# Initial message pass of a graph network: weighting moved to GpSimd, transposing copy moved to ScalarE, and edge attributes read from the sorted rows

## The diff under test

- GpSimd does the multiplication by the score and the addition of the gated features, both edge-major, in place; VectorE no longer does either.
- ScalarE turns the sum to feature-major order for the long scan; it no longer copies attributes and destinations, and the two dense tables and their stores are gone.
- The scan of the per-source rows and the long scan have coefficients of their own in PSUM; VectorE takes the long scan of a tile after the score of the next one. Row tiles have three buffers instead of two.
- The layers load 41 floats out of each 172-float row, attributes and destination together, in place of two dense loads.

```diff
-    ea = [sb(f"ea{h}", [P, TC, RBF]) for h in range(2)]
-    di = [sb(f"di{h}", [P, TC], I32) for h in range(2)]
+    ea = [sb(f"ea{h}", [P, TC, C_SRC]) for h in range(2)]
...
+            er3 = [*er, sb("er2", [P, TC, WROW], F32, ctx)[:, :, :]]
...
+            @block.gpsimd
+            def _(pool):
+                def weigh(t):
+
+                    prod = pf_all[:, t.h, :].rearrange("p (t f) -> p t f", f=H)
+                    pool.wait_ge(sc_ok[t.h], t.n + 1)
+                    nc.gpsimd.tensor_tensor(
+                        prod, er3[t.b][:, :, C_HC:C_G], sc[t.h][:, :].unsqueeze(2).broadcast_to([P, TC, H]), ALU.mult
+                    ).then_inc(t1_ok[t.h], 1)
+                    pool.wait_ge(t1_ok[t.h], t.n)
+                    nc.gpsimd.tensor_tensor(prod, prod, er3[t.b][:, :, C_G:WROW], ALU.add).then_inc(t2_ok[t.h], 1)
+                    pool.wait_ge(t2_ok[t.h], t.n)
+                    nc.gpsimd.sem_inc(er_used[t.b], 1)
...
             @block.scalar
             def _(act):
-                def keep(i, h):
...
-                    nc.scalar.copy(di[h][:, :], er[h][:, :, C_DST].bitcast(I32))
-                    nc.scalar.copy(ea[h][:, :, :], er[h][:, :, 0:RBF]).then_inc(ea_ready[h], 1)
-                    act.wait_ge(ea_ready[h], n + 1)
-                    act.dma_start(ea_v[:, bass.ds(k * TC, TC), :], ea[h][:, :, :]).then_inc(ea_sent[h], 16)
-                    act.dma_start(dst_v[:, bass.ds(k * TC, TC)], di[h][:, :]).then_inc(ea_sent[h], 16)
...
+                def turn(t):
+
+                    act.wait_ge(t2_ok[t.h], t.n)
+                    act.wait_ge(so_ready[t.h], t.n)
+                    nc.scalar.copy(v[t.h][:, 0:H, 1:TC + 1],
+                                   pf_all[:, t.h, :].rearrange("p (t f) -> p f t", f=H)).then_inc(v_in[t.h], 1)
...
+                with act.Fori(0, LOOPS) as i:
+                    for j in range(SIX):
+                        t1, t2 = (Tile(i, x) if x < SIX else Tile(i + 1, x - SIX) for x in (j + 1, j + 2))
+                        spread_q(t2)
+                        spread_v(t1)
+                        store(Tile(i, j))
+                        turn(t1)
...
             @block.vector
...
-                    c.link(nc.vector.tensor_tensor(
-                        prod, row[:, :, C_HC:C_G], sc[h][:, :].unsqueeze(2).broadcast_to([P, TC, H]), ALU.mult))
...
-                    nc.vector.tensor_tensor(
-                        v[h][:, 0:H, 1:TC + 1], prod.rearrange("p t f -> p f t"),
-                        row[:, :, C_G:WROW].rearrange("p t f -> p f t"), ALU.add).then_inc(er_used[h], 1)
...
+                    for j in range(1, SIX + 1):
+                        now, ahead = (Tile(i, x) if x < SIX else Tile(i + 1, x - SIX) for x in (j, j + 1))
+                        queries(c, now)
+                        flags_of(c, ahead)
+                        scores(c, now)
+                        sums(c, Tile(i, j - 1))
...
     def edge_pass(kind, run):
...
-        rows_v = (bydst if kind == "nbr" else ea_s).rearrange("(p t) f -> p t f", p=P)
+        rows_v = (bydst if kind == "nbr" else wide[:, 0:C_SRC]).rearrange("(p t) f -> p t f", p=P)
...
-                            sp.dma_start(di[h][:, :], dst_v[:, bass.ds(k * TC, TC)]).then_inc(m["row_landed"][h], 16)
...
-                                idx = di[h][:, t:t + 1]
+                                idx = ea[h][:, t, C_DST:C_DST + 1].bitcast(I32)
```

More of the change, by code:

```diff
@@ L99, in build @@
         wide = nc.dram_tensor("edge_rows_by_src", (S, WROW), F32, kind="Internal").ap()
-        ea_s = nc.dram_tensor("edge_attr_by_src", (S, RBF), F32, kind="Internal").ap()
-        dst_s = nc.dram_tensor("dst_by_src", (S, 1), I32, kind="Internal").ap()
         bydst = nc.dram_tensor("edges_by_dst", (S, 2), I32, kind="Internal").ap()
@@ L1092, in build @@
         held.close()
-        passes(nc, a, root, sb, sem, cleared, two, psum, bank, (wide, ea_s, dst_s, bydst, fill, state, nodes, qnodes),
+        passes(nc, a, root, sb, sem, cleared, two, psum, bank, (wide, bydst, fill, state, nodes, qnodes),
                (iota_f, pidx, ident, ones, count, first_i[0], last_i))
@@ L1108, in passes @@
 def passes(nc, a, root, sb, sem, cleared, two, psum, bank, tabs, cst):
-    wide, ea_s, dst_s, bydst, fill, state, nodes, qnodes = tabs
+    wide, bydst, fill, state, nodes, qnodes = tabs
     iota_f, pidx, ident, ones, count, first_i, last_i = cst
@@ L1237, in init_pass, with ring @@
             used = []
-            def two_(name):
-                used.extend(sem(f"{name}{h}_in", sems_ctx) for h in range(2))
-                return used[-2:]
+            def ring(name, k):
+                used.extend(sem(f"{name}{h}_in", sems_ctx) for h in range(k))
+                return used[-k:]
             clear_ctx.callback(cleared, used)
[L1244 to L1248, removed]
+            er_in, er_used, flags_ready = (ring(n, 3) for n in ("er_in", "er_used", "flags_ready"))
+            fill_in, qi_ready, sc_ok, t1_ok, t2_ok, v_in, cv_ready, v_done, so_ready, so_sent = (
+                ring(n, 2) for n in ("fill_in", "qi_ready", "sc_ok", "t1_ok", "t2_ok", "v_in", "cv_ready", "v_done",
+                                     "so_ready", "so_sent"))
+            cq_ready, q_done, chain, hold = (ring(n, 1)[0] for n in ("cq_ready", "q_done", "chain", "hold"))
+            er3 = [*er, sb("er2", [P, TC, WROW], F32, ctx)[:, :, :]]
+            k13 = [*k1, sb("k12", [P, TC + 1], F32, ctx)]
+            CQW, CVW = GF * (TC + 1), (H + 1) * (TC + 1)
+            cq = psum[:, 0:CQW].rearrange("p (f t) -> p f t", f=GF)
+            cv = [psum[:, b * 512:b * 512 + CVW].rearrange("p (f t) -> p f t", f=H + 1) for b in (2, 5)]
             er_v = wide.rearrange("(p t) f -> p t f", p=P)
@@ L1251, in init_pass, with __init__ @@
             state_v = state[0:S, :].rearrange("(p t) f -> p t f", p=P)
-            ea_v = ea_s.rearrange("(p t) f -> p t f", p=P)
-            dst_v = dst_s.rearrange("(p t) o -> p (t o)", p=P)
+            SIX = 6
+            LOOPS = (NT - 2) // SIX
+            assert SIX * LOOPS + 2 == NT
+            class Tile:
+                def __init__(self, i, j):
+                    self.k = SIX * i + j
+                    self.h, self.b = j % 2, j % 3
+                    self.n = (SIX // 2) * i + j // 2 + 1
+                    self.m = (SIX // 3) * i + j // 3 + 1
             block = ctx.enter_context(nc.Block())
@@ L1257, in _, with load @@
             def _(sp):
[L1258 to L1266, removed]
+                def load(t):
+                    sp.wait_ge(er_used[t.b], t.m)
+                    sp.dma_start(er3[t.b], er_v[:, bass.ds(t.k * TC, TC), :]).then_inc(er_in[t.b], 16)
+                    sp.wait_ge(qi_ready[t.h], t.n)
+                    sp.dma_start(pf_all[:, 2 + t.h, :], fill_v[:, bass.ds(t.k * (TC * H), TC * H)]
+                                 ).then_inc(fill_in[t.h], 16)
@@ new lines, in _ @@
+                with sp.Fori(0, LOOPS) as i:
+                    for j in range(SIX):
+                        load(Tile(i, j))
+                for j in range(2):
+                    load(Tile(LOOPS, j))
+            @block.gpsimd
[10 more added lines that the diff above has]
+                    nc.gpsimd.sem_inc(er_used[t.b], 1)
+                with pool.Fori(0, LOOPS) as i:
+                    for j in range(SIX):
+                        weigh(Tile(i, j))
+                for j in range(2):
+                    weigh(Tile(LOOPS, j))
@@ L1268, in _ @@
             @block.scalar
             def _(act):
-                def keep(i, h):
-                    n, k = i + 1, 2 * i + h
-                    act.wait_ge(er_in[h], 16 * n)
-                    act.wait_ge(ea_sent[h], 32 * n)
-                    nc.scalar.copy(di[h][:, :], er[h][:, :, C_DST].bitcast(I32))
-                    nc.scalar.copy(ea[h][:, :, :], er[h][:, :, 0:RBF]).then_inc(ea_ready[h], 1)
-                    act.wait_ge(ea_ready[h], n + 1)
-                    act.dma_start(ea_v[:, bass.ds(k * TC, TC), :], ea[h][:, :, :]).then_inc(ea_sent[h], 16)
-                    act.dma_start(dst_v[:, bass.ds(k * TC, TC)], di[h][:, :]).then_inc(ea_sent[h], 16)
@@ new lines, in spread_v, with spread_q @@
+                def spread_v(t):
+                    act.wait_ge(flags_ready[t.b], t.m)
+                    act.wait_ge(v_done[t.h], t.n)
+                    nc.scalar.sem_inc(hold, 1)
+                    nc.scalar.copy(cv[t.h], flags(t.k, 1).unsqueeze(1).broadcast_to([P, H + 1, TC + 1])
+                                   ).then_inc(cv_ready[t.h], 1)
+                def spread_q(t):
+                    act.wait_ge(flags_ready[t.b], t.m)
+                    act.wait_ge(q_done, t.k + 1)
+                    nc.scalar.sem_inc(hold, 1)
+                    nc.scalar.copy(cq, flags(t.k, 1).unsqueeze(1).broadcast_to([P, GF, TC + 1])
+                                   ).then_inc(cq_ready, 1)
+                    act.wait_ge(fill_in[t.h], 16 * t.n)
```

(111 more changed lines are left out.)

## The program it belongs to

```python
gate = jax.nn.silu(edge_attr @ F1W + F1b) @ F2W + F2b
gate = gate + (ei * (ej @ adapt)).sum(-1, keepdims=True)   # ei = emb[z[src]], ej = emb[z[dst]]
msg = gate * h[dst] * (cw * mj)[:, None]                   # mj = node_mult[dst]
agg = jax.ops.segment_sum(msg, src, num_segments=N)        # initial pass
tot = jnp.clip(jax.ops.segment_sum(mj, src, num_segments=N), 1e-08, None)
h = _ln(h + agg / tot[:, None], gn, bn)
for i in range(4):                                         # layers
    score = (qi * kj).sum(-1) + 0.1 * (edge_attr * qi[:, :RBF]).sum(-1) + logm[dst]
    ...                                                    # softmax over the edges of a source
    aggi = jax.ops.segment_sum(alpha[:, None] * m, src, num_segments=N)
    z = jnp.concatenate([h, aggi], axis=-1) @ Wu[i]
    h = _ln(h + leaky(z), go[i], bo[i])
```

## The kernel as it stood

| | before |
|---|---|
| time, median of 3 | 14509.68 us (14502.36 to 14515.4) |
| profiled execution | 14514.83 us, span 14513.0 us |
| VectorE busy over the span | 7046.7 us (49%) |
| ScalarE busy | 4610.7 us (32%) |
| GpSimd busy | 9727.0 us (67%) |
| DMA, mean | 101 GB/s |
| initial pass, row loads | first issued at 2835.2 us, last at about 3620 us |

### Profiler output for the unedited kernel

One profiled execution on the slowest core, in us unless ns is written; L12 is line 12 of the kernel. 1 busy time (PEld: TensorE's weight loads), 2 busy tenths in 40 slices (PEclk: granted clock), 3 DMA queues, 4 the chain that ended last, 5 costly groups with the idle time before them and its releaser, 6 DMA issues. The chain is left out here.

```text
span 14513.0 us, 87092 instructions
## 1 busy us (share of the span) xinstructions
PE 2541.7 (18%) x17725; PEld 1826.6 (13%) x17725; DVE 7046.7 (49%) x10086; ACT 4610.7 (32%) x5307; POOL 9727.0 (67%) x10069
## 2 busy tenths in 40 slices
PE   7688888500100000100000100000100000000000
PEld 3366666400000000100000100000100000000000
DVE  8677777699444444444444444444444444211112
ACT  7566666544222222222222222222222222111111
POOL 2277777500677777677777777776777776677776
PEclk9977777655555555555555555555555555555555
DMA  8033333488233333233333233333333333111211
GB/s 319 19 111 111 110 112 110 144 310 311 74 97 93 94 96 90 73 94 95 94 97 85 76 95 96 94 96 84 79 95 94 94 97 82 35 40 40 42 40 37
DMA packets 687000, 1471.85 MB, mean 101 GB/s; under 512 B 312628, under 2 KB 397300, under 8 KB 672228
## 3 DMA queue, kind: packets, MB, share of 16 engines
q0 software_dynamic: 347104, 503.20, 15.4%
q1 hardware_dynamic: 275206, 694.30, 14.5%
q10 hardware_dynamic: 64638, 273.82, 4.7%
HBM read 925.19 MB, written 545.37 MB: 101 GB/s over the span
## 5 line engine op out<-in xcount | busy, mean ns | idle before, releaser
L1443 POOL DMA_INDIRECT arena<-node_rows,di x6272 | 5946.7, 948 | 2031.9 <-issue 2003.6
L1530 DVE SCALAR_TENSOR_TENSOR arena<-ea,arena 128x1120 f32<-128x1120 f32 x224 | 299.3, 1336 | 3895.3 <-DMA arena<-node_rows,di 3895.3
L902 POOL DMA_INDIRECT edge_rows_by_src<-rows_pl,pos_pl x1568 | 1641.5, 1047 | 512.5 <-issue 475.4
L1443 POOL DMA_INDIRECT arena<-source_rows,pair_i x1568 | 1482.9, 946 | 545.7 <-issue 500.2
L1581 DVE TENSOR_TENSOR_SCAN v<-banks,v 128x1421 f32<-128x1421 f32 (+1 forms) x280 | 869.7, 3106 | 1456.0 <-ACT v L1465 1448.3
L1677 PE MATMUL banks<-ident,vc 128*49 128x128 f32 x6 | 2.5, 421 | 8180.9 <-DVE diag L1693 8180.9
L1475 ACT ACTIVATE banks<-d 128x28 f32<-128x28 f32 x224 | 44.3, 198 | 4208.1 <-DVE d L1561 4208.1
L1677 PEld LDWEIGHTS banks<-ident,vc 128*49 128x49 f32 x6 | 1.0, 158 | 8182.5 <-issue 8182.5
L1487 ACT COPY so<-v 128x1372 f32<-128x1372 f32 (+1 forms) x280 | 759.8, 2714 | 181.4 <-DVE v L1581 181.4
L1536 DVE TENSOR_TENSOR_SCAN banks<-banks,qi 128x1392 f32<-128x1392 f32 x224 | 686.7, 3065 | 7.7
L1658 POOL DMA_INDIRECT fx<-state_rows,fix_i x6 | 5.7, 950 | 971.3 <-POOLq L1594 865.0
(11 more groups left out here) (354 smaller groups left out, 12126.6 us busy)
## 6 DMA issues: line engine op xcount, KB each, us to landing
state_rows<-so ACTq DMA_DIRECT2D x336, 700.0 KB, 3.3
arena<-fill_rows SPq DMA_DIRECT2D x280, 672.0 KB, 5.4
ea<-edge_attr_by_src SPq DMA_DIRECT2D x224, 560.0 KB, 3.7
arena<-node_rows,di POOLq DMA_INDIRECT x6272, 2.5
arena<-edge_rows_by_src SPq DMA_DIRECT2D x28, 2408.0 KB, 8.1
er<-edge_rows_by_src SPq DMA_DIRECT2D x28, 2408.0 KB, 8.1
dst_fill_rows<-zeros_cn SPq DMA_DIRECT2D x56, 1134.0 KB
new_d_pl<-dst_fill_rows SPq DMA_DIRECT2D x196, 324.0 KB, 3.3
```

Source lines behind the costliest of these rows:

```text
L902: nc.gpsimd.indirect_dma_start(out=wide, out_offset=bass.IndirectOffsetOnAxis(ap=pos[q][:, j:j + 1], axis=0), in_=rows[q][:, j, :], in_off ...
L1443: nc.gpsimd.indirect_dma_start(out=out, out_offset=None, in_=src, in_offset=bass.IndirectOffsetOnAxis(ap=idx, axis=0)).then_inc(m["g_lande ...
L1530: nc.vector.scalar_tensor_tensor(gh[:, :, 0:RBF], ea[h][:, :, 0:RBF], 0.1, gh[:, :, 0:RBF], ALU.mult, ALU.add).then_inc(m["rows_used"][h], 1)
```

## Expected

VectorE was taken to bound the initial pass and GpSimd's gather issue the layers: 14510 - 190 (pass) + 40 (layers' first loads) = 14360 us, 8 in 10 between 14230 and 14570.

## Timing with the edit

Faster: a run takes 0.81% less time than it did.

| | before | after |
|---|---|---|
| time, median of 4 runs each | 14507.51 us (14502.36 to 14515.4) | 14388.97 us (14382.77 to 14395.93) |
| ratio after / before | | 0.9919, 95% interval 0.9907 to 0.9932 |
| profiled span | 14513.0 us | 14380.9 us |

The kernel is faster by 118.5 us, 0.8%; the forecast was 150 us.

What follows compares the result with a forecast made beforehand.

Steps and rivals of the forecast that it cites:

- The direction: Initial pass: VectorE sets the pace, so taking multiplication and turning addition from it makes the kernel faster, chance 0.72.
- the tile of 11 us: Initial pass: a tile falls from 14.4 to 11 us, gaining 190 us over 56 tiles.
- three limits near 10 us: Initial pass, per tile: VectorE about 9.7 us, ScalarE about 9 us, transfers 10.2 us.
- VectorE's remaining 9.7 us: Initial pass: VectorE's 13.9 us a tile less 4.2 us for the multiplication and turning addition.
- GpSimd's two operations: Initial pass: multiplication and addition moved to GpSimd stay hidden if together under about 7 us a tile.
- The limit by transfers: Initial pass: transfers fall from about 4.35 to 3.78 MB a tile, 10.2 us at 372 GB/s.
- ScalarE's sum: Initial pass: 7.1 us a tile, less attribute copy 1.1, plus turning copy 2.7, about 9 us.
- The loss in the layers: Layers: only each of four layers' first attribute load is exposed, perhaps 13 us instead of 3.7; 40 us lost.
- The feared crowding: Layers: small pieces slow gather landing, 2 us more per 224 tiles, 450 us, giving 14810 us; slower overall 0.20.

## Review

### Why the prediction was right, and where its terms were off

**The direction, and what set it.** The forecast was that VectorE bounds the initial pass and that taking two operations from it shortens the pass. That is what happened: a tile of the pass went from 14.35 to 11.95 us, 2.40 x 55 = 132 us. Between the first and the last long scan (VectorE's sum by source, one per tile) VectorE's busy time fell from 13.74 to 11.49 us a tile, 2.25 of the 2.40 us, and its idle time by 0.15. The main cause of the measured 118.5 us is thus the 4.2 us a tile of multiplication and addition that left VectorE, of which 2.1 us came back as follows. The third row buffer and the scans' own coefficients were not run by themselves, so what they add is not shown.

The profiled spans differ by 132.1 us as well, but that is partly chance: the two executions are near the slow end of the runs before and the fastest after. In these two, 6.9 us are won before the pass begins (first row load at 2835.2 us against 2828.3 us), in stages that the change leaves alone.

**The term that was mis-sized: the tile of 11 us.** It was taken from three limits near 10 us (VectorE's remaining 9.7 us, ScalarE's 9 us, transfers at 10.2 us), and GpSimd's two operations were called hidden as long as they took under 7 us a tile. They took 2.44 + 3.03 = 5.5 us, so the condition held, and the work was still not hidden. VectorE's copy of the long scan's carry (49 values kept for the next tile, from SBUF to SBUF), which fell into the time of GpSimd's addition, took 2286 ns instead of 204 and ended 0.07 us after the addition: 2.1 us a tile given back, of 4.2. Three runs show that the addition is the cause. With the addition left out the copy took 204 ns and a tile 9.93 us, close to the 9.7 us that were left to VectorE in the forecast. With that copy's output moved to PSUM it took 248 ns, and the next copy from SBUF to SBUF, of the per-source scan's carry, grew from 231 to 1866 ns. With both carries in PSUM neither copy was held, the tile fell to 10.64 us, and the kernel took 0.9862 of the time before (0.9846 to 0.9879) instead of 0.9919 (0.9907 to 0.9932). The other suspect, ScalarE reading v at the same instant, is ruled out: it read v beside the copy in all three runs.

The Trainium skill states this in "SBUF — State Buffer", section "Who interferes with whom": VectorE and GpSimd share a pair of SBUF ports, which is held for a whole instruction, and a VectorE copy in a two-port mode blocks fully while GpSimd has it. The trace agrees: in 55 tiles the copy ended 0.05 to 0.07 us after the addition. That the held copies ran in a two-port mode is not something a trace shows. By the same section a VectorE instruction with at most one SBUF input outside those modes does not contend. Here too the trace agrees: the long scan, which has v in SBUF and its coefficients in PSUM, took 3119 ns with and without GpSimd's multiplication beside it. "VectorE: DVE Perf Modes", section "Why PSUM operands drop a tier", adds that an operand in PSUM rules the two-port mode out; the copies into PSUM took 0.24 to 0.25 us beside the addition.

**The limit by transfers did not bind, and its figure was too high.** It was put at 10.2 us a tile. At 11.95 us a tile the DMA share in the pass was 0.84, so the transfers were not what held it. The sum behind the figure mixed units: 3780 KB of 1024 bytes are 3.87 MB, which at the forecast's 372 GB/s gives 10.4 us. But with GpSimd's addition left out the same transfers went through in 9.93 us a tile, at a share of 0.96. With both carries in PSUM the share was 0.92, and VectorE waited 37 us in all for row tiles, 8.3 us of it for the first two. Their loads are issued when GpSimd's addition has freed a buffer; that this release, and not the transfers, then sets the pace is likely but was not tested by itself.

**ScalarE's sum held, but for a term left out.** It was put at 9 us a tile. Its five copies take 2.73 + 2.47 + 1.71 + 1.35 + 0.94 = 9.2 us; the turning copy, priced at 2.7 us, took 2.47, and a second copy of coefficients for the scans, 0.94 us, was not in the sum.

**The loss in the layers was overstated.** It was put at 40 us, from 13 us for the first load of each layer in 164 B pieces. A load in such pieces lands in 5.4 us (median of all layer tiles) instead of 3.7, and the gathers' wait for the first loads grew from 28.3 to 34.6 us over all four layers. Reading the rows that way in the kernel before changed its time by a ratio of 1.0004 (0.9994 to 1.0013), about 6 us of 14492 with the interval on both sides of nothing. The feared crowding did not occur: GpSimd issued 1107 gathers in 1400 us of a layer where it had issued 1102, and they landed in 2.4 us against 2.5. The overstated loss and the understated tile partly cancel, so it is in part luck that the forecast of 14360 us lay within 29 us of the 14388.97 us measured.

### What to carry to other kernels

Work that is moved to GpSimd is not free when it fits into GpSimd's idle time: look at which VectorE copies from SBUF to SBUF fall into its span, for each can wait to the end of the running GpSimd instruction, and that wait appears as busy time of a tiny copy. Moving one such copy hands the wait to the next one; it disappears only when none is left in the span, here by keeping two small carries in PSUM. And before a transfer is feared, see which engine waits for it: an attribute load in many short pieces cost nothing that could be measured behind gathers that take about 36 us a tile.

### What was not expected of the hardware

- 574 KB fetched as 3584 pieces of 164 B land in 5.4 us, against 3.7 us for 560 KB from a dense table; the DMA share of the layer stretch rose by 0.05 only, from 0.34 to 0.39.
- GpSimd's multiplication of 128x1344 values took 2.44 us where VectorE's took 1.55, a ratio of 1.57. Its addition took 3.01 to 3.04 us in all 56 tiles, 55 of them with a VectorE copy held beside it: VectorE waited, GpSimd did not.
